# Steps of a 42-step engine schedule re-sequenced, with new PSUM bank groups

**Trace summary.** One profiled execution on the slowest core, in us unless ns is written; L12 is line 12 of the kernel. 1 busy time (PEld: TensorE's weight loads), 2 busy tenths in 40 slices (PEclk: granted clock), 3 DMA queues, 4 the chain that ended last, 5 costly groups with the idle time before them and its releaser, 6 DMA issues.

```text
span 1524.4 us, 40191 instructions
## 1 busy us (share of the span) xinstructions
PE 1454.8 (95%) x14528; PEld 1419.3 (93%) x14528; DVE 1217.8 (80%) x4559; ACT 897.9 (59%) x2027; POOL 504.8 (33%) x926
## 2 busy tenths in 40 slices
PE   4699999999999999999999999999999999999884
PEld 4599999999999999999999999999999999999873
DVE  5578888888888888888888888888888888888753
ACT  4556665556666556666555666655566665566531
POOL 4113433233334233343323333333333342333322
PEclk9799999999999999999999999999999999999896
DMA  6232222222221223222222232122332322223200
GB/s 209 53 57 57 67 42 59 48 64 67 57 62 42 57 57 64 59 65 48 55 50 60 67 57 67 42 57 50 64 67 57 54 49 54 58 65 57 53 11 11
DMA packets 235682, 89.18 MB, mean 59 GB/s; under 512 B 206832, under 2 KB 235248, under 8 KB 235488
## 3 DMA queue, kind: packets, MB, share of 16 engines
q1 hardware_dynamic: 234912, 85.63, 26.8%
q0 software_dynamic: 576, 0.99, 0.3%
HBM read 23.66 MB, written 12.58 MB: 24 GB/s over the span
## 4 chain that ended last, share of the span: by engine, by line
PE 93%; DVE 2%; ACT 1%; DMA 1%; issue 1%; POOL 1%; SPq 0%; DVEq 0%; POOLq 0%; ACTq 0%
PE bank L342 81%; PE bank L348 4%; PE bank L419 4%; PE bank L407 2%; PE bank L426 1%; DMA pT<-prob_parts 1%; DMA pT<-w 1%; PE bank L438 0%; ACT prob L507 0%; SPq L323 0%; DMA x_sb<-x 0%; DVE weights L570 0%; ACT prob_parts L515 0%; ACT work L556 0%; ACT weights L478 0%
## 5 line engine op out<-in xcount | busy, mean ns | idle before, releaser
L342 PE MATMUL bank<-h,weights 128*128 128x256 f32 x3456 | 431.5, 282 | 2.9 <-DVE h L749 2.9
L342 PEld LDWEIGHTS bank<-h,weights 128*128 128x128 f32 x3456 | 418.1, 190 | 3.7 <-issue 3.6
L507 ACT ACTIVATE prob<-prob,rmin 128x128 f32<-128x128 f32 x768 | 244.0, 392 | 4.3 <-DVE rmin L664 4.3
L342 PE MATMUL bank<-weights,h 128*128 128x384 f32 x1152 | 227.8, 342 | 0.0
L342 PE MATMUL bank<-hA,weights 128*128 128x256 f32 x1728 | 220.4, 284 | 1.4 <-DVE hA L594 1.4
L485 ACT ACTIVATE n<-bank 128x512 fp32r<-128x512 f32 x192 | 114.2, 595 | 182.1 <-PE bank L342 181.0
L342 PEld LDWEIGHTS bank<-hA,weights 128*128 128x128 f32 x1728 | 213.3, 191 | 1.7 <-DVE hA L594 1.7
L342 PEld LDWEIGHTS bank<-weights,h 128*128 128x128 f32 x1152 | 194.6, 188 | 6.3
L594 DVE TENSOR_TENSOR n<-bank,n 128x512 fp32r<-128x512 f32 x192 | 129.1, 686 | 58.6 <-ACT n L485 58.1
L808 POOL TENSOR_SCALAR less_mean_gnn<-mv_gnn 128x2 f32<-128x2 f32 x64 | 32.8, 513 | 428.1 <-DVE mv_gnn L599 428.1
L664 DVE CUSTOM_DVE_ANT_0 prob<-bank,adj_sb 128x128 f32<-128x128 f32 x768 | 170.9, 287 | 0.1
(11 more groups left out here) (109 smaller groups left out, 2455.8 us busy)
## 6 DMA issues: line engine op xcount, KB each, us to landing
x_sb<-x SPq DMA_DIRECT2D x32, 384.0 KB, 3.2
out<-x SPq DMA_DIRECT2D x32, 384.0 KB, 2.7
adj_sb<-adj SPq DMA_DIRECT2D x32, 128.0 KB, 2.1
pT<-prob_parts SPq DMA_TRANSPOSE x256, 2.8
x<-w SPq DMA_DIRECT2D x3, 576.0 KB, 4.7
pT<-w SPq DMA_DIRECT2D x3, 576.0 KB, 6.0
prob<-w SPq DMA_DIRECT2D x2, 576.0 KB, 8.0
prob_parts<-w SPq DMA_DIRECT2D x2, 576.0 KB, 6.3
```

The lines of the kernel that those rows point to most:

```text
L342: mm = pe.matmul(out, lhsT, rhs, start=(n == 0), stop=(n == len(pairs) - 1))
L507: e = act.activation(prob[:, a * C + h // HC, :], prob[:, a * C + h // HC, :], ACT.Exp, bias=rmin[:, j, h:h + 1], scale=-1.0)
```

**Old kernel.**

| | before |
|---|---|
| device time, median of 3 (lowest to highest) | 1526.22 us (1525.73 to 1530.09) |
| profiled execution: its own time / span | 1526.11 us / 1524.4 us |
| busy, share of the span: PE / PEld / DVE / ACT / POOL | 95 / 93 / 80 / 59 / 33 % |
| granted TensorE clock, mean | 0.978 |
| PE busy in 300 to 600 us | 300.00 of 300.00 us |
| PE busy in 0 to 30, 30 to 60, 60 to 90 us | 11.69, 18.26, 24.79 us |
| PE busy in 1421 to 1470, 1470 to 1525 us | 43.12, 26.52 us |
| chain that ended last: PE / DVE | 93 / 2 % |

**Task.**

```python
h = jnp.maximum(_layernorm(x, axis=-1), 0.0)
x = x + _L0_gnn_ref(h, adj, adj, Wq, Wk, Wv, bv, Wo, bo)   # q,k,v; softmax(qk*scale+2adj) @ v @ Wo.T + bo
h = jnp.maximum(_layernorm(x, axis=-1), 0.0)
x = x + _L1_gnn_ref(h, adj, W_left, W_right, W_lin, b_lin, ln_a, ln_b)
...
for l in range(L):                                          # L = 2, inside _L1_gnn_ref
    m_left  = einsum('bsh,oh->bso', h, W_left[l])
    m_right = einsum('bsh,oh->bso', h, W_right[l])
    u_left  = einsum('bih,bjh->bij', h, m_left) / temper
    u_right = einsum('bih,bjh->bij', h, m_right) / temper
    u = u_left * adj_tri + u_left * diag_mask + u_right * swapaxes(adj_tri, 1, 2)
    delta_exp_u = exp(u) * adj
    attention = delta_exp_u / (sum(delta_exp_u, axis=2, keepdims=True) + 1e-10)
    h_lin = einsum('bsh,oh->bso', h, W_lin[l]) + b_lin[l]
    ctx = matmul(attention, h_lin)
    h = relu(_layer_norm(ctx, ln_a[l], ln_b[l]))
return h
```

**Modification.** The sequences of steps in ORDER are replaced on every engine, and so are the bank groups in BANK. On TensorE, N02 moves from before T1a to behind N00; QK2 moves from behind C01 to behind V0; OT1 moves behind HTb and HTa; WO1 and N10 move from the head of the table to its end with their offsets raised by one, which leaves their place among their neighbours. The other steps keep their order there (of the S steps only S03 and S13 issue matmuls, the rest wait for their bank). ScalarE splits V at the end of a pass and not at the head of the next, behind a new wait for PV of the group before. VectorE takes QK0 before QK1, V1 before V0, and QK2 in the same pass; in the first pass the weight matrices 3 and 4 are split behind QK0, 5 behind QK1, and the constants are made behind QK1. The matmuls and their operands are the same. The diff, without the tables BANK, SP and POOL:

```diff
@@ -69,46 +69,45 @@
 
 
 BANK = {
...
 ORDER = {
-        ("ld_x", 2), ("ld_adj", 2), ("pth01", 1), ("pth00", 1), ("ptl00", 1), ("ptl01", 1), ("pth10", 1), ("ptl10", 1),
-        ("pth11", 1), ("ptl11", 1), ("out", -1)],
+        ("ld_x", 2), ("ld_adj", 2), ("pth01", 1), ("ptl01", 1), ("pth00", 1), ("ptl00", 1), ("out", -1), ("pth10", 1),
+        ("pth11", 1), ("ptl11", 1), ("ptl10", 1)],
     "PE": [
-        ("WO1", 0), ("N10", -1), ("N11", -1), ("N12", -1), ("HL10", -1), ("T2b", 0), ("T2a", 0), ("U1", -1), ("S02", 1),
-        ("S00", 1), ("S01", 1), ("S03", 1), ("HL11", -1), ("AT", 0), ("N01", 0), ("S10", 1), ("C11", -1), ("C10", -1),
-        ("N02", 0), ("T1a", 2), ("N00", 0), ("S12", 1), ("S11", 1), ("HL00", 0), ("S13", 1), ("HL01", 0), ("T1b", 2), ("U0", 0),
-        ("PV0", 1), ("QK0", 2), ("QK1", 2), ("C00", 0), ("C01", 0), ("QK2", 2), ("OT0", 1), ("V0", 2), ("PV1", 1), ("WO0", 1),
-        ("OT1", 1), ("HTb", 0), ("HTa", 0), ("V1", 2)],
+        ("N11", -1), ("N12", -1), ("HL10", -1), ("T2b", 0), ("S02", 1), ("T2a", 0), ("S00", 1), ("S01", 1), ("U1", -1),
+        ("S03", 1), ("HL11", -1), ("AT", 0), ("N01", 0), ("C11", -1), ("C10", -1), ("T1a", 2), ("N00", 0), ("S11", 1),
+        ("N02", 0), ("S12", 1), ("S10", 1), ("HL00", 0), ("S13", 1), ("HL01", 0), ("T1b", 2), ("U0", 0), ("PV0", 1), ("QK0", 2),
+        ("QK1", 2), ("C00", 0), ("C01", 0), ("OT0", 1), ("V0", 2), ("QK2", 2), ("PV1", 1), ("WO0", 1), ("HTb", 0), ("HTa", 0),
+        ("OT1", 1), ("V1", 2), ("WO1", 1), ("N10", 0)],
     "ACT": [
-        ("N10", -1), ("V0", 1), ("V1", 1), ("N11", -1), ("xn2_1", 0), ("xn2_0", 0), ("N12", -1), ("HL10", -1), ("T2b", 0),
-        ("T2a", 0), ("xn1_0", 2), ("U1.e", -1), ("HL11", -1), ("xn1_1", 2), ("AT", 0), ("x01", 1), ("x03", 1), ("x02", 1),
-        ("N01", 0), ("ph01", 1), ("x00", 1), ("ph00", 1), ("T1a", 2), ("N02", 0), ("N00", 0), ("z1_0", -1), ("z1_1", -1),
-        ("HL00", 0), ("x11", 1), ("HL01", 0), ("T1b", 2), ("x10", 1), ("ph10", 1), ("x13", 1), ("U0.e", 0), ("x12", 1),
-        ("ph11", 1), ("QK1", 2), ("QK0", 2), ("OT0", 1), ("QK2", 2), ("z0_1", 0), ("z0_0", 0), ("OT1", 1), ("HTb", 0),
-        ("HTa", 0)],
+        ("N10", -1), ("N11", -1), ("xn2_1", 0), ("xn2_0", 0), ("N12", -1), ("HL10", -1), ("T2b", 0), ("T2a", 0), ("xn1_1", 2),
+        ("xn1_0", 2), ("U1.e", -1), ("HL11", -1), ("x02", 1), ("AT", 0), ("x03", 1), ("ph01", 1), ("N01", 0), ("x01", 1),
+        ("x00", 1), ("T1a", 2), ("ph00", 1), ("N00", 0), ("N02", 0), ("z1_1", -1), ("z1_0", -1), ("HL00", 0), ("x11", 1),
+        ("T1b", 2), ("x10", 1), ("ph10", 1), ("x13", 1), ("HL01", 0), ("x12", 1), ("U0.e", 0), ("ph11", 1), ("OT0", 1),
+        ("QK1", 2), ("QK0", 2), ("QK2", 2), ("z0_1", 0), ("z0_0", 0), ("V0", 2), ("HTb", 0), ("OT1", 1), ("HTa", 0), ("V1", 2)],
     "DVE": [
-        ("QK2", 1), ("HTb.h", -1), ("HTa.h", -1), ("HTb.l", -1), ("HTa.l", -1), ("WO1", 0), ("ln2_st", 0), ("ln2_ag", 0),
-        ("N10", -1), ("ln1_st", 2), ("N11", -1), ("ln1_ag", 2), ("V0", 1), ("N12", -1), ("HL10", -1), ("V1", 1), ("T2b", 0),
-        ("T2a", 0), ("U1.m", -1), ("U1.w", -1), ("S01", 1), ("U1.d", -1), ("U1.dh", -1), ("HL11", -1), ("U1.dl", -1),
-        ("S03", 1), ("S02", 1), ("S00", 1), ("C11", -1), ("C10", -1), ("gst11", -1), ("gst10", -1), ("N01", 0), ("gag1", -1),
-        ("pl01", 1), ("pl00", 1), ("r00", 1), ("N02", 0), ("N00", 0), ("T1a", 2), ("S11", 1), ("S13", 1), ("S10", 1),
-        ("S12", 1), ("HL00", 0), ("T1b", 2), ("U0.m", 0), ("y0", -1), ("U0.w", 0), ("pl10", 1), ("U0.d", 0), ("y1", -1),
-        ("U0.dh", 0), ("PV0.r", 1), ("U0.dl", 0), ("HL01", 0), ("PV0.n", 1), ("pl11", 1), ("PV0.o", 1), ("C00", 0), ("C01", 0),
-        ("gst00", 0), ("gst01", 0), ("gag0", 0), ("QK1", 2), ("QK0", 2), ("OT0", 1), ("r01", 1), ("PV1.r", 1), ("PV1.n", 1),
-        ("PV1.o", 1), ("WO0", 1), ("OT1", 1)],
+        ("ln2_st", 0), ("ln2_ag", 0), ("N10", -1), ("ln1_st", 2), ("N11", -1), ("ln1_ag", 2), ("N12", -1), ("V1", 1), ("V0", 1),
+        ("HL10", -1), ("T2b", 0), ("T2a", 0), ("U1.m", -1), ("S01", 1), ("U1.w", -1), ("S02", 1), ("U1.d", -1), ("U1.dh", -1),
+        ("HL11", -1), ("U1.dl", -1), ("S03", 1), ("S00", 1), ("C11", -1), ("C10", -1), ("gst11", -1), ("gst10", -1),
+        ("gag1", -1), ("pl01", 1), ("N01", 0), ("T1a", 2), ("r00", 1), ("pl00", 1), ("N00", 0), ("N02", 0), ("S11", 1),
+        ("S10", 1), ("S12", 1), ("HL00", 0), ("S13", 1), ("y1", -1), ("T1b", 2), ("U0.m", 0), ("y0", -1), ("U0.w", 0),
+        ("pl10", 1), ("HL01", 0), ("U0.d", 0), ("PV0.r", 1), ("U0.dh", 0), ("PV0.n", 1), ("U0.dl", 0), ("pl11", 1),
+        ("PV0.o", 1), ("C00", 0), ("C01", 0), ("gst00", 0), ("gst01", 0), ("gag0", 0), ("OT0", 1), ("r01", 1), ("QK0", 2),
+        ("QK1", 2), ("PV1.r", 1), ("PV1.n", 1), ("PV1.o", 1), ("QK2", 2), ("HTb.h", 0), ("OT1", 1), ("HTb.l", 0), ("HTa.h", 0),
+        ("HTa.l", 0), ("WO0", 1), ("WO1", 1)],
...
@@ -243,8 +242,8 @@
         LOADS = ((0, 0), (1, 1), (2, 2), (3, 3), (4, 0), (5, 1), (6, 2), (7, 3), (8, 0), (9, 1))
         STAGE_OF = dict(LOADS)
         SPLIT_AFTER = {
-            "ACT": {"": (0,), "xn1_1": (1,), "T1b": (2, 3), "QK1": (4, 5), "QK0": (6,), "QK2": (7,), "V0": (8,), "V1": (9,)},
-            "DVE": {"ln1_ag": (0,), "T1b": (1, 2), "QK1": (3, 4), "QK0": (5,), "QK2": (6, 7), "V0": (8,), "V1": (9,)}}
+            "ACT": {"": (0,), "xn1_0": (1,), "T1b": (2, 3), "QK1": (4, 5), "QK0": (6,), "QK2": (7,), "V0": (8,), "V1": (9,)},
+            "DVE": {"ln1_ag": (0,), "T1b": (1, 2), "QK0": (3, 4), "QK1": (5,), "QK2": (6, 7), "V1": (8,), "V0": (9,)}}
 
...
@@ -499,6 +498,7 @@
                     hi(step, g, qk[:, p, HI, 2 * k:2 * k + 2, :], 2 * T, "p (c t) -> p c t", c=2)
                 elif step[0] == "V":
                     j = int(step[1])
+                    wait_filled(act, f"PV{j}", g - 1)
                     hi(step, g, v2[:, HI, j, :, 0:D], H, "p (h d) -> p h d", h=NH)
...
@@ -752,7 +752,7 @@
                 run(step, g)
                 if g == 0:
                     split_weights(SPLIT_AFTER["DVE"].get(step, ()))
-                    if step == "QK0":
+                    if step == "QK1":
                         make_constants()
```

More of the change, by code:

```diff
@@ L71 @@
 BANK = {
[L72 to L79, removed]
+    0: ["T2b", "N01", "S13", "C00", "PV1", "OT1", "WO1"],
+    1: ["N11", "T2a", "HL11", "T1a", "HL01", "C01", "HTa"],
+    2: ["HL10", "S03", "N00", "T1b", "QK2", "N10"],
+    3: ["S10", "V0"],
+    4: ["S02", "HL00", "PV0", "OT0"],
+    5: ["N12", "U1", "AT", "C10", "S12", "QK1", "WO0"],
+    6: ["S01", "C11", "S11", "U0", "V1"],
+    7: ["S00", "N02", "QK0", "HTb"],
 }
@@ L83 @@
     "SP": [
[2 rows of a table removed]
[2 rows of a table added]
     "PE": [
[5 rows of a table removed]
-    "ACT": [
[5 rows of a table removed]
-        ("HTa", 0)],
-    "DVE": [
[9 rows of a table removed]
[5 rows of a table added]
+    "ACT": [
[5 rows of a table added]
+    "DVE": [
[9 rows of a table added]
     "POOL": [
-        ("ln2", 0), ("ln1", 2), ("xbo0", 2), ("ml", 0), ("xbo1", 2), ("gn1", -1), ("mu", 0), ("za0", -1), ("za1", -1),
-        ("zb0", -1), ("zb1", -1), ("gn0", 0)],
+        ("ln2", 0), ("ln1", 2), ("xbo1", 2), ("xbo0", 2), ("ml", 0), ("gn1", -1), ("mu", 0), ("za1", -1), ("za0", -1),
+        ("zb1", -1), ("zb0", -1), ("gn0", 0)],
 }
```

**Forecast.** TensorE, busy without a gap, was taken to bound the even stretch. From 1526.2 us, even stretch 0, first pass +8 and last pass 0 gave 1534 us, stated as 1533.5 us, range 1525 to 1538.

**Effect.** Run time went up by 0.81%.

| | before | changed |
|---|---|---|
| device time, median (lowest to highest) | 1525.73 us (1523.36 to 1530.09) | 1537.69 us (1535.44 to 1540.15) |
| ratio to the kernel before, 95% interval | | 1.0081 [1.0063, 1.0099] |
| profiled execution: its own time / span | 1526.11 / 1524.4 us | 1537.53 / 1535.8 us |

What follows compares the result with a forecast made beforehand.

Steps and rivals of the forecast that it cites:

- TensorE without gaps bounds the even stretch: Even stretch: TensorE is busy without a gap, so only the distances between matmul starts can gain.
- the moved blocks keep their spacing: Even stretch: products of QK2 and N02 stay near 118 ns each; even 1 ns a product would be 1.2 us in all.
- no new wait appears there: Even stretch, term one: every moved result keeps over half a microsecond until needed; 0, give or take 1.5 us.
- the constants come about 3 us later: First pass: VectorE's splits of QK0 and QK1 both wait for 24.64 us, so constants and V0 come about 3 us later.
- QK2 behind V0 makes the late start 6 to 10 us: First pass: QK2 and splits of weights 6 to 9 come behind V0, delaying VectorE's first score work; term two +8 us.
- the engines in order carry it to the end: After the first pass: engines working in order carry most of the 6 to 10 us late start to the end.
- the strongest way to the other side: First pass's later idle swallows the delay, even stretch gains 1 to 3 ns a moved product: 1523 us; faster 0.12.

**Why the prediction named the right side and missed the size.**

**Main cause.** The changed kernel took 1537.69 us against 1525.73 us (1.0081, interval 1.0063 to 1.0099). It has no more work; some of its steps start late, in two places. The larger: in the first pass TensorE reached the even rhythm 7.7 us later, because QK2 was put behind a V0 that waits for VectorE's constants, and because VectorE took QK0 first and so made its weight splits and the constants later. With QK2 put ahead of V0 in the first pass alone the kernel took 1531.17 us, with VectorE's old order of QK1, QK0 and the splits alone 1532.25 us. The smaller: 3.7 us over 29 passes of the even stretch, in which PV1 (probabilities times values, item 1) at times waited for a transposing transfer. With QK2's place in the first pass and VectorE's order both put back, and with them the old order of SyncE's transfers for item 1 and the store behind them, the kernel took 1526.23 us, 1.0011 (1.0001 to 1.0020) of the kernel before: nearly all of the loss is accounted for.

**That TensorE without gaps bounds the even stretch, and that the moved blocks keep their spacing: right.** Behind V0, QK2 takes 2.12 us to the next start when nothing holds up that step, as it did behind C01. The steps of a pass outside the four distances that changed sum to 35.272 us against 35.257 us.

**That no new wait appears there, 0 give or take 1.5 us: wrong, and this is the step that missed.** It measured +3.7 us. The reason given was that every moved result keeps over half a microsecond until it is needed. Two results did not keep it.
- The transposing transfers that PV1 needs, whose sequence on SyncE changed too, are not named in the prediction. Each starts at the earliest 1.3 us after the one in front of it, and ptl10 had been put behind ptl11, whose data come last. The last landing came 0.64 us before PV1's start (median), where it had come 2.09 us before it, and a transfer that lands 0.7 us or more later than usual, as some did in both kernels, now holds up TensorE. The distance from QK2 to PV1 rose from 2.12 us to 2.27 us on average, with single stalls up to 0.9 us. With ptl10 ahead of pth11 and ptl11, and the store last, it was 2.126 us and the kernel took 1526.23 us; with the store last and ptl10 left behind the other three it was 2.246 us and 1528.25 us.
- The low part of T1b, which QK0 needs, was ready 0.9 us before QK0's start, and is ready 0.15 us before it now that VectorE makes the result y1 first. PV0 to QK0 rose from 0.918 to 1.015 us. It was hidden in the sum: the 36 products of QK0 and QK1 took 4.17 us and not 4.33 us in 16 of 29 passes (2 of 28 before). That is luck as far as the runs show, since with QK0 just as late in the run of 1526.23 us they did so in 4 of 29.

**That the constants come about 3 us later: right in kind, 2.0 us in size.** V0 started at 31.17 us instead of 29.20. The prediction took over the time at which the kernel before had the high part of QK0, 24.64 us; it was there at 23.58 us. With VectorE's old order V0 started at 27.29 us, so that order by itself is worth up to 3.9 us.

**That QK2 behind V0 makes the late start 6 to 10 us, and that the engines in order carry it to the end: right.** The forecast was +8 us; the first score work was 7.6 us late, the first PV product 7.4 us, the first HTb 7.7 us, and the last pass took 120.0 us in both kernels, so nothing was made up in 1400 us. The 8 us was not added up from terms, and one of its parts (the constants) was 1 us off, so that it fits to 0.3 us is in part luck. Counted from the kernel's first transpose to HTb, QK2's place alone gave back 4.8 us of 7.9, VectorE's order alone 3.3 us, and both with SyncE's whole old sequence 7.1 us.

**The sum.** 1526.2 + 8 + 0 made 1534 us, stated as 1533.5; +7.7 and +3.7 make 11.4 us, which is the difference of the two spans. So what the prediction is short of lies in the even stretch. The time of 1537.69 us is at the very edge of the range (1525 to 1538 us), and the measured ratio times the time before (1.0081 x 1526.22) is 1538.6 us, outside. Of the strongest way to the other side, the first half, that the first pass's later idle time swallows the delay, did not happen; the second, a quicker pace of the products beside new neighbours, did not come for the moved QK2, and for the 36 products of QK0 and QK1 it gave only what their late start had cost.

**What stays open.** With no transfer wait left, PV0 to QK0 is still longer than before: 1.010 us against 0.918 us in the kernel that took 1526.23 us. On VectorE y1 takes 1.22 us in the changed kernel's rows while GpSimd adds to the other item's part of c_sb, against 0.54 us for y0 after it. No run took that overlap away, or put y1 back behind the low part of T1b. The Trainium skill, "SBUF — State Buffer", section "SBUF: two separate sides", says that a VectorE instruction with two SBUF inputs and a GpSimd instruction that reads SBUF exclude each other for a whole instruction; the trace agrees, since y1 ends 0.41 or 0.42 us after the end of GpSimd's add in each of the 32 passes of the changed kernel, and so does the first of the two results in 30 passes of the kernel before, where it mostly took 0.61 us. Open too is why a block of products takes the pace of 113 or of 118 ns; in the kernel of 1526.23 us the quicker pace was worth 2.4 us, as much as the late QK0 cost.

**What to carry to other kernels.**

A re-sequenced software pipeline has three prices: a pass in the even stretch, the fill and the drain. When the bound engine is already without gaps, read the first pass before anything else, because a step put behind a one-time wait (constants, a weight split) delays everything behind it, and an even stretch without idle time has nothing to make it up with: here 7.7 us stayed 7.7 us over 1400 us. And for every consumer list all its producers, the transfers too; for transfers from one issuing engine compare their order with the order in which their data become ready, since one that is ready early gains nothing behind one that is ready last. Tables of different engines fit one another: putting SyncE's old order back beside VectorE's new one moved the wait from PV1 to PV0 (2.235 to 2.389 us from U0 to PV0), and the kernel took 1538.64 us, no less than with the new order. Look also at how long before its use each result is ready, and not only whether it waits: a transfer that landed 2.09 us early hid its own scatter, and one that lands 0.64 us early does not.

**What the runs showed of the hardware.**

- A transposing transfer holds SyncE for about 1.2 us, and the next starts 1.3 us after it at the earliest (four in 5.98 to 6.15 us), while the plain store of 384 KB takes it 0.39 to 0.53 us in the rows shown.
- Such a transfer mostly lands about 2.75 us after its issue, but the last of the four took over 3.4 us, up to 4.5, in 6 of 29 passes of the kernel before.
- Products of 256 columns at full granted clock go at 118 or at 113 ns from start to start, one pace for a whole block: 6.36 or 6.12 us for 54 of them, 4.33 or 4.17 us for the 36 of QK0 and QK1. A late start does not decide it: QK0 started as late (1.01 us behind PV0) in the changed kernel and in the one that took 1526.23 us, and the quicker pace came in 16 of 29 passes and in 4 of 29.
- The VectorE instruction of y1, with two SBUF inputs, ended 0.41 or 0.42 us after the GpSimd add beside it in each of 32 passes, and took 1.22 us in the rows shown; the same instruction for y0, with no add beside it, took 0.54 us.
- The waits that the profile lists for TensorE (2.9 us in the even stretch) were less than the distances of starts showed (4.1 us at PV1 alone).
